# Score tiles over three PSUM banks each, and exponentials head by head, in a 16-head attention block

## The diff under test

Score tiles of step 2 and later go over three banks (0 to 2) in turn, and a tile waits for the row maximum of three tiles before, not two. Transposed tiles go over banks 3 to 5 in turn; each waits for the exponential of three tiles before, and each tells ScalarE on its own that it is ready. ScalarE takes one head (512 columns) per instruction, twice as many instructions in all. In the first two steps, which run beside other products, score tiles keep two banks.

```diff
+        def s_bank(step, r):
+            return r % 2 if step < 2 else (16 * (step - 2) + r) % 3
+        def st_bank(step, kt, pos):
+            return 3 + (16 * step + 4 * kt + pos) % 3
...
-            act.sem_inc(sm["st_free"], 2)
...
-                    for p in range(2):
-                        act.wait_ge(sm["st_ready"], 8 * n + 2 * kt + p + 1)
-                        act.activation(a_buf[:, (4 * n + kt) % A_BUFS, 2 * p:2 * p + 2, :], ps[:, 2 + 2 * p:4 + 2 * p, :],
-                                       ACT.Exp).then_inc(sm["st_free"], 1)
-                        if kt == 1 and p == 1:
+                    for pos, h in enumerate(HEADS):
+                        act.wait_ge(sm["st_ready"], 16 * n + 4 * kt + pos + 1)
+                        act.activation(a_buf[:, (4 * n + kt) % A_BUFS, h, :], bank(st_bank(n, kt, pos)), ACT.Exp) \
+                            .then_inc(sm["st_free"], 1)
+                        if kt == 1 and pos == 3:
...
-                dve.tensor_reduce(mneg[:, step % 2, r:r + 1], bank(r % 2), AX.X, ALU.max, negate=True) \
+                dve.tensor_reduce(mneg[:, step % 2, r:r + 1], bank(s_bank(step, r)), AX.X, ALU.max, negate=True) \
...
-                dst = bank(r % 2)
+                dst = bank(s_bank(step, r))
+                back = 2 if step < 2 or 16 * (step - 2) + r < 2 else 3
                 if 16 * step + r >= 2:
-                    pe.wait_ge(sm["s_max"], 16 * step + r - 1)
+                    pe.wait_ge(sm["s_max"], 16 * step + r + 1 - back)
...
-                if half == 1:
-                    pe.wait_ge(sm["st_free"], 8 * step + 2 * kt + pair + 1)
-                ins = pe.matmul(bank(2 + h), stk[at:at + MROW + PARTS, u, 0, pair, P * kt:P * (kt + 1)],
+                pos = HEADS.index(h)
+                tile = 16 * step + 4 * kt + pos
+                if tile >= 3:
+                    pe.wait_ge(sm["st_free"], tile - 2)
+                ins = pe.matmul(bank(st_bank(step, kt, pos)), stk[at:at + MROW + PARTS, u, 0, pair, P * kt:P * (kt + 1)],
                                 stk[at:at + MROW + PARTS, u, 1, pair, :], start=True, stop=u % 2 == 1)
-                if u % 2 == 1 and half == 0:
+                if u % 2 == 1:
                     ins.then_inc(sm["st_ready"], 1)
...
-                    pe.wait_ge(sm["st_free"], 2 + 8 * step + 2 * kt + 2)
+                    pe.wait_ge(sm["st_free"], 16 * step + 4 * kt + 4)
```

More of the change, by code:

```diff
@@ L1067, in score_diag @@
                 if step % 2 == 0:
-                    ins = pe.matmul(bank(r % 2)[:, P * q:P * (q + 1)], ident_h(half, f), diag_h(half, f),
+                    ins = pe.matmul(bank(s_bank(step, r))[:, P * q:P * (q + 1)], ident_h(half, f), diag_h(half, f),
                                     start=False, stop=f == 1)
@@ L1087, in score_t_diag @@
                 if step % 2 == 0:
-                    ins = pe.matmul(bank(2 + h)[:, P * kt:P * (kt + 1)], ident_h(half, f), diag_h(half, f),
-                                    start=False, stop=f == 1)
-                    if half == 0 and f == 1:
+                    ins = pe.matmul(bank(st_bank(step, kt, HEADS.index(h)))[:, P * kt:P * (kt + 1)],
+                                    ident_h(half, f), diag_h(half, f), start=False, stop=f == 1)
+                    if f == 1:
                         ins.then_inc(sm["st_ready"], 1)
```

## What the kernel has to compute

```python
def _mha(x, wq, wk, wv, wo, bias):          # S = 512, H = 16, dh = 8
    q, k, v = (split_heads(x @ w) for w in (wq, wk, wv))
    scores = jnp.einsum('bqhd,bkhd->bhqk', q, k) / np.sqrt(dh) + bias
    a = jax.nn.softmax(scores, axis=-1)
    return jnp.einsum('bhqk,bkhd->bqhd', a, v).reshape(b, s, dm) @ wo
o1 = _mha(nx, *grid, -abs(i - j))   # even steps of the kernel
o4 = _mha(nx, *sem, 0)              # odd steps of the kernel
```

## The kernel as it stood

| | |
|---|---|
| time, median of 3 (lowest, highest) | 334.15 us (334.12, 336.06) |
| profiled execution, its span | 336.13 us, 334.3 us |
| granted TensorE clock, share of full | 0.99 |
| busy: PE, DVE, ACT, POOL | 307.0, 250.5, 188.2, 85.0 us |
| chain that ended last | PE 69%, DVE 22%, ACT 4% |
| 74.5 to 234.5 us: busy PE, DVE, ACT | 149.11, 135.90, 115.31 of 160 us |
| 234.5 to 262 us: busy PE, DVE, ACT | 26.73, 10.62, 19.30 of 27.5 us |
| 72 to 228 us: transposes of L1116, of L1127 | 8.3 us, 4.6 us of PE (12 steps) |
| 72 to 228 us: VectorE idle before row maxima | 23.0 us (200 row maxima) |

### Its profile

The page is one execution under the profiler, slowest core; times in us unless marked ns, Lnnn a source line. Parts: engine busy times, 40 slices in busy tenths (PEclk is TensorE's granted clock), DMA queues, the critical chain, the costliest instruction groups (busy, mean ns, idle before and its releaser), DMA issues.

```text
span 334.3 us, 6968 instructions
## 1 busy us (share of the span) xinstructions
PE 307.0 (92%) x2775; PEld 152.3 (46%) x2775; DVE 250.5 (75%) x539; ACT 188.2 (56%) x249; POOL 85.0 (25%) x137
## 2 busy tenths in 40 slices
PE   8899999798998998998997999999999899997885
PEld 4465554343442433433442333333444566666673
DVE  3586668688888988888887978988630879868973
ACT  1574234677767767867765777777867321232411
POOL 4510110107587303104325185101200010402110
PEclk9799999999999999999998999999999999999999
DMA  7797920831011001011101011010000000000002
GB/s 255 166 308 199 355 81 3 247 133 51 15 36 51 25 27 51 16 34 51 38 16 49 2 51 49 3 51 3 0 3 2 0 0 3 1 2 0 0 3 63
DMA packets 17948, 20.40 MB, mean 61 GB/s; under 512 B 1942, under 2 KB 16858, under 8 KB 17502
## 3 DMA queue, kind: packets, MB, share of 16 engines
q1 hardware_dynamic: 17916, 19.96, 20.1%
HBM read 10.84 MB, written 6.82 MB: 53 GB/s over the span
## 4 chain that ended last, share of the span: by engine, by line
PE 69%; DVE 22%; ACT 4%; issue 2%; POOL 1%; DVEq 0%; ACTq 0%
PE ps L1059 19%; PE ps L1103 18%; DVE mneg L663 11%; PE ps L1004 7%; PE ps L1068 3%; PE ps L1116 3%; PE ps L987 2%; PE ps L1079 2%; PE ps L1252 2%; PE ps L953 2%; PE ps L1187 2%; PE ps L1088 2%; PE ps L1032 1%; ACT parts L498 1%; DVE x_sb L767 1%
## 5 line engine op out<-in xcount | busy, mean ns | idle before, releaser
L663 DVE TENSOR_REDUCE mneg<-ps 128x1 f32<-128x512 f32 x256 | 166.5, 683 | 39.3 <-PE ps L1068 23.0
L498 ACT ACTIVATE parts<-ps 128x1024 f32<-128x1024 f32 x128 | 130.1, 1021 | 53.9 <-PE ps L1088 27.8
L1059 PE MATMUL ps<-stk 60*128 60x512 bf16 x256 | 96.4, 388 | 12.0 <-DVE mneg L663 9.9
L1079 PE MATMUL ps<-stk 63*128 63x512 bf16 x256 | 91.0, 388 | 1.5 <-ACT parts L498 1.0
L1103 PE MATMUL ps<-parts,vb 128*32 128x256 f32 x1024 | 81.4, 393 | 0.2 <-ACT oev L489 0.2
L1059 PEld LDWEIGHTS ps<-stk 60*128 60x128 bf16 x256 | 23.2, 93 | 76.0 <-DVE mneg L663 41.9
L1068 PE MATMUL ps<-cb 64*128 64x128 bf16 x256 | 35.0, 216 | 0.0
L324 POOL CAST mprt<-mneg 128x16 bf16<-128x16 f32 x16 | 3.4, 211 | 118.8 <-DVE mneg L663 92.1
L1088 PE MATMUL ps<-cb 64*128 64x128 bf16 x256 | 33.0, 216 | 0.0
L1103 PEld LDWEIGHTS ps<-parts,vb 128*32 128x32 f32 x1024 | 20.6, 108 | 22.0 <-issue 13.8
L1068 PEld LDWEIGHTS ps<-cb 64*128 64x128 bf16 x256 | 24.4, 96 | 13.6
(11 more groups left out here) (155 smaller groups left out, 375.4 us busy)
## 6 DMA issues: line engine op xcount, KB each, us to landing
kv<-kv SPq DMA_DIRECT2D x2, 896.0 KB
stk<-qk_gk SPq DMA_DIRECT2D x16, 96.0 KB, 2.2
stk<-qk_gq SPq DMA_DIRECT2D x16, 96.0 KB, 2.3
stk<-qk_sk SPq DMA_DIRECT2D x16, 96.0 KB, 2.3
stk<-qk_sq SPq DMA_DIRECT2D x16, 96.0 KB, 2.3
stk<-mrow SPq DMA_DIRECT2D x64, 3.0 KB
wc<-pk_c SPq DMA_DIRECT2D x1, 1024.0 KB, 5.7
qk_gk<-parts SPq DMA_DIRECT2D x2, 384.0 KB, 3.7
```

What stands on the lines that cost most here:

```text
L498: act.activation(a_buf[:, (4 * n + kt) % A_BUFS, 2 * p:2 * p + 2, :], ps[:, 2 + 2 * p:4 + 2 * p, :], ACT.Exp).then_inc(sm["st_free"], 1)
L663: dve.tensor_reduce(mneg[:, step % 2, r:r + 1], bank(r % 2), AX.X, ALU.max, negate=True) \
L1059: ins = pe.matmul(dst, stk[at:at + MROW, u, 1, pair, P * q:P * (q + 1)], stk[at:at + MROW, u, 0, pair, :], start=True, stop=u % 2 == 1)
L1079: ins = pe.matmul(bank(2 + h), stk[at:at + MROW + PARTS, u, 0, pair, P * kt:P * (kt + 1)], stk[at:at + MROW + PARTS, u, 1, pair, :], start ...
```

## Measured

The edit saved 5.8% of the run time.

The changed kernel takes 315.25 us (313.58 to 316.21, four runs) against 334.13 us of the kernel before, measured beside it: a ratio of 0.942 (95% interval 0.938 to 0.947), 19 us less. The forecast was 328 us with a range of 322 to 335: the direction was right, and the size was a third of what came. The profiled span is 313.4 us, 20.9 less than before. The profiled execution of the kernel before was one of its longer ones (336.06 us, 1.9 above the median), so differences read from the two profiles come out somewhat larger than the 19 us of the medians.

A forecast was written before the change was run, and what follows sets the result against it. The fuller engine was to bound each step: TensorE even ones (12.6 us), VectorE odd ones (11.1). Of about 10 us gain over 14 steps 7.5 counted, less 1.5 for ScalarE: net 6 less, 328 us, likely 322 to 335.

The forecast's parts named there:

- TensorE's floor in even steps: Even steps with row maxima: eight units of 1.44 us plus 1.1 us of transposes, about 12.6 us, 0.7 less than before.
- The odd steps: Steps without the diagonal matmuls: VectorE is the floor, 11.1 us expected, 0.8 less than before.
- The share that is realised: Over the 14 steps with row maxima: of about 10 us of possible gain, 7.5 us were counted on.
- ScalarE's price: Exponentials of 512 columns: two take about 1.18 us where one of 1024 took 1.02; the last two steps lose some 1.5 us.
- The other side: Transposed tiles on three banks wait for exponentials after ScalarE's evacuations, 0.5 us a step: 339 us; slower by over 1%: 0.14.

## Review

### Why the forecast had the direction and missed the size

**The main cause.** With two score banks, TensorE may write a tile only when the row maximum of two tiles before is done. Each pause of TensorE (half a product with the values, the transposes) starves VectorE, and VectorE then holds TensorE. The third bank gives one tile of slack, and the kernel went from 334.13 to 315.25 us, a ratio of 0.942. In the stage VectorE's waits for a score tile fell from 22.2 to 8.9 us, and those of TensorE's weight loads for a row maximum from 39.4 to 20.5. Put back to two score banks with everything else of the change kept, it took 336.21 us, 1.001 of the kernel before measured beside it: the bank is worth about 20 us and the rest by itself nothing. The old kernel with its two banks reached the same ratio of 0.942 (315.44 us) when its row maxima were taken over every second key, which cut one from 683 to 418 ns: what had cost was the time that a bank is away, and not VectorE's load, since the change left the row maxima at full length. The forecast of 328 us, 6 us less, named this mechanism, and that part was right; what failed was how much it had to give. What the split of the exponentials does is make room: with two heads per instruction squeezed into the three banks left, the kernel took 352.04 us, TensorE waiting 31.4 us for ScalarE between 80 and 250 us.

**The term that failed most: TensorE's floor in even steps.** TensorE works in units: two pairs of a score tile and a transposed tile, then half a product with the values. The forecast read one unit of an even step as 1.44 us (171.55 to 172.99 us in the kernel before), took it as a stretch in which TensorE waited for nobody, charged eight of them and the transposes, and got 12.6 us as the least that an even step can take. The even step measured 11.27 us. That unit held a wait for VectorE after all, which no idle time beside its rows names. Rows of the kernel before, inside the unit (start, busy, engine): the row maximum of two tiles before the second pair's, the second pair, the product.
```profile
171.31 0.63 DVE L663 TENSOR_REDUCE mneg<-ps 128x1 f32<-128x512 f32 x1
...
171.99 0.09 PEld L1059 LDWEIGHTS ps<-stk 60*128 60x128 bf16 x1
...
172.43 0.16 PEld L1103 LDWEIGHTS ps<-parts,vb 128*32 128x32 f32 x8
```
The row maximum ended at 171.94 us, the second pair began 0.05 us later, and the product 0.88 us behind the unit's start. The same place of an even step in the changed kernel, start of a unit, its product, start of the next:
```profile
137.61 0.09 PEld L1067 LDWEIGHTS ps<-stk 60*128 60x128 bf16 x1 [0.41 <-issue]
...
138.27 0.16 PEld L1113 LDWEIGHTS ps<-parts,vb 128*32 128x32 f32 x8
138.84 0.09 PEld L1067 LDWEIGHTS ps<-stk 60*128 60x128 bf16 x1 [0.41 <-issue]
```
The product begins 0.66 us behind the start and the unit takes 1.23 in place of 1.44; with row maxima over every second key it takes the same 1.22 (136.86 to 138.08 us), so VectorE no longer holds it. This is the lighter kind of unit, toward the end of an even step, where the transposed tiles already belong to the next step and have no bias matmuls. The six others of the step, which have them, take 1.33 us here (136.28 to 137.61). Six of 1.33 and two of 1.22 make 10.4 us, and the transposes add only about 0.8 us more to the 11.27 measured, not 1.1. The floor of 12.6 us was thus 1.3 us too high. The length of an even step in the kernel before was misread too: the 13.30 us taken for it ran 0.44 us too far, one pair into the next step; from GpSimd's cast to cast it is 12.87. So the forecast gave an even step 0.7 us of gain where 1.6 came.

**The odd steps.** VectorE was to be their floor at 11.1 us; five of the seven took 10.4 to 10.5, the first 10.65, and one with a long reciprocal 11.73. The forecast had the busy share at hand, 10.26 of 11.93 us, and did not take it as the floor. Row maxima of 680 ns behind one another start 0.60 us apart (seven took 4.27 us together), so by an estimate 16 take 9.7 us, and with the 0.5 us of normalisation an odd step needs 10.2. The gain was 1.4 us, not 0.8.

**The share that is realised.** The sum allowed 1.5 us for two steps and then only three quarters of it. Measured were about 3.0, and there was next to nothing more to have: with VectorE's work cut by 61.5 us (row maxima over every second key) the changed kernel fell only from 315.25 to 312.39 us. No deduction was called for.

**ScalarE's price.** Two heads were to cost 1.18 us where one instruction took 1.02, and the last two steps 1.5 us. Four exponentials of 591 ns in a row took 2.00 us in all, 0.47 us from start to start ((2.00 - 0.59) / 3): two take 0.94 us, against the 0.92 us from the start of one exponential of 1024 columns (164.14 us) to the start of the instruction behind it (165.06 us). Row of the kernel before, then of the changed one:
```profile
164.14 1.02 ACT L498 ACTIVATE parts<-ps 128x1024 f32<-128x1024 f32 x1 [0.49 <-PE ps L1088]
```
```profile
143.56 2.00 ACT L505 ACTIVATE parts<-ps 128x512 f32<-128x512 f32 x4
```
The stretch behind the last row maxima grew by 0.2 us (95.4 to 95.6). The forecast had cited a spacing of 0.48 us, read from two other instructions of ScalarE, and did not use it in the term. The Trainium skill, "ScalarE: Activation LUTs", section "What ACT_TABLE_LOAD costs", states that back-to-back ACTIVATEs overlap by about 93 ns; the trace agrees in kind, with 0.12 us (0.59 long, 0.47 apart).

**The other side.** The forecast's way to a slower kernel, that three banks for the transposed tiles make TensorE wait for ScalarE behind its two copies out of PSUM in each step, did not occur: with scores on two banks and exponentials per head, three or four banks for them measured 336.21 and 335.54 us, and in the changed kernel TensorE's weight loads waited 1.9 us for exponentials in the whole stage.

**A gain that nobody had counted.** Once in the stage VectorE makes a reciprocal of 1.74 us between row maxima. In the kernel before TensorE stood for 1.77 us behind it:
```profile
179.75 0.39 PE L1059 MATMUL ps<-stk 60*128 60x512 bf16 x1 [1.77 <-DVE mneg L663]
```
In the 5 us from 180 to 185 us TensorE's granted clock averaged 0.66 of full (0.50, which is 1.2 GHz, the lower level, from 181 to 184 us); that step took 14.47 us, 2.6 over its kind. The two kernels with scores on two banks and exponentials per head show the same 0.66 there. In the changed kernel TensorE's longest wait there was 1.2 us, the clock stayed at 1.00 there, and the step took 11.73, 1.3 over its kind. The two stretches, before and after (columns: length, then busy PE, PEld, DVE, ACT, POOL, and the granted clock):
```profile
180.00:185.00 5.00, 5.00 (x38) 1.57 (x36) 2.79 (x5) 1.72 (x2) 1.59 (x1) 0.66 0.03 9
```
```profile
165.00:170.00 5.00, 3.75 (x40) 1.33 (x40) 4.83 (x7) 3.23 (x7) 3.42 (x2) 1.00 0.29 81
```
How much of the loss was the wait and how much the lower clock was not parted. Of the 20.9 us that the profiles differ in the stage, 9.8 came in six even steps, 8.4 in six odd ones and 2.7 in this one.

The pattern could be seen ahead. The Trainium skill, "Perfetto Trace Analysis", section "Optimization Strategy", says that the same gap repeated on the engine that should be saturated can mean too few buffers in SBUF or PSUM. In this trace it held: TensorE's weight loads for scores waited 86 times for a row maximum in 163 us, and one more bank took 20.9 us away.

### What to carry to other kernels

Where two engines hand tiles back and forth and both show idle time that the other ends, an extra buffer between them can recover nearly all of it, as it did here; bound the gain by each engine's own work per step, not by a stretch in which one of them merely shows no idle time. Take such a floor from the shortest spacing of its instructions in the trace, not from durations, since instructions in a row overlap. If buffers are short, look for a consumer on the other stream that takes two at once: splitting its instruction was free here, while keeping it whole on one bank less left the kernel 16 us slower than before, third score bank included.

### What the runs showed of the hardware

- The overlap of instructions in a row is large enough to decide a bound: row maxima of 680 ns (512 elements from PSUM) start 0.60 us apart, and exponentials of 591 ns (512 columns) 0.47 us apart (four in 2.00 us). Halving the elements of a row maximum took it from 683 to 418 ns.
- One wait of 1.77 us of TensorE was followed by a granted clock of 0.66 over 5 us (0.50 for 3 us of it); where the extra bank shortened the wait to at most 1.2 us, it stayed at full.
- An exponential of 1024 columns and two of 512 in a row differ by 0.02 us in how long they keep ScalarE from its next instruction (0.92 and 0.94 us).
